# Expert scatters: GpSimd waits for landing after every second unit, for both units

### What does this kernel compute?

```python
def _L0_ffn_ref(h, gate_w, gate_b, w1, b1, w2, b2):
    ...
    T = B * L                                          # 16384 tokens, D = 64, F = 256, E = 8
    C = max(1, math.ceil(CAPACITY_FACTOR * T / E))     # 2560 slots for each expert
    x = h.reshape(T, D)
    logits = x @ gate_w + gate_b
    probs = jax.nn.softmax(logits, axis=-1)
    idx = jnp.argmax(probs, axis=-1)
    ...
    kept = pos < C
    buf = jnp.zeros((E, C, D), dtype=h.dtype).at[idx, pos_safe].set(x, mode='drop')
    hmid = jax.nn.relu(jnp.einsum('ecd,edf->ecf', buf, w1) + b1[:, None, :])
    ybuf = jnp.einsum('ecf,efd->ecd', hmid, w2) + b2[:, None, :]
    y_tok = ybuf[idx, pos_g] * (prb * kept)[:, None]
```

### What does the change do?

The wait for landing moves. After every second unit (an odd `local`) GpSimd waits for the scatters of the unit before and of this unit, and adds one to `y_free` for each. After the other units it waits for nothing. The two waits behind the last unit are gone. The order in which units are given free, and their number, stay.

```diff
@@ -532,12 +532,11 @@
                         else:
                             with pool.If(held > P * (UT * b + tiles[0])):
                                 scatter(tiles)
-                    if not (isinstance(k, int) and k == 0 and local < LAG):
-                        landed((b - LAG) % NU)
+                    if local % 2 == 1:
+                        landed((b - 1) % NU)
+                        landed(b)
 
             each_pair(pool, pair)
-            for n in range(LAG):
-                landed((NU - LAG + n) % NU)
 
         @block.scalar
         def _(act):
```

### What does the profiler show before the change?

The page is one execution under the profiler, slowest core; times in us unless marked ns, Lnnn a source line. Parts: engine busy times, 40 slices in busy tenths (PEclk is TensorE's granted clock), DMA queues, the critical chain, the costliest instruction groups (busy, mean ns, idle before and its releaser), DMA issues.

```text
span 465.5 us, 5284 instructions
## 1 busy us (share of the span) xinstructions
PE 272.2 (58%) x1503; PEld 191.0 (41%) x1503; DVE 249.7 (54%) x691; ACT 152.5 (33%) x275; POOL 229.8 (49%) x235
## 2 busy tenths in 40 slices
PE   8687555266656549270038898708396284569361
PEld 5566454255645548170014454404153042335151
DVE  5788393485847485824003588414374143248852
ACT  2363315033331514030005667313262233235200
POOL 0106747247474757576773433756427474741300
PEclk9576566565666665555559999867598575759877
DMA  7992201103000000000027133103031030100099
GB/s 233 413 413 86 71 12 43 42 14 100 12 14 7 14 10 14 12 15 12 14 60 129 32 69 85 40 20 80 15 83 42 17 77 26 33 13 7 8 351 370
DMA packets 39096, 36.16 MB, mean 78 GB/s; under 512 B 29035, under 2 KB 31660, under 8 KB 39074
## 3 DMA queue, kind: packets, MB, share of 16 engines
q1 hardware_dynamic: 29474, 25.71, 18.1%
q0 software_dynamic: 7264, 5.87, 4.6%
q10 hardware_dynamic: 2336, 4.33, 2.4%
HBM read 16.23 MB, written 21.36 MB: 81 GB/s over the span
## 4 chain that ended last, share of the span: by engine, by line
DVE 21%; another core or an unknown queue 21%; PE 18%; issue 14%; ACT 12%; POOL 6%; DMA 5%; SPq 1%; ACTq 0%; POOLq 0%; DVEq 0%
ACT hid L654 7%; PE psD L1208 7%; POOL slot_rows L487 6%; DVE squares L766 3%; DMA x_flat<-token_out 2%; PE psC L1195 2%; PE psX L1195 2%; PE psD L1136 2%; DVE rows L863 2%; DVE mix L884 1%; DMA pix<-in_x_dram 1%; DVE mix L889 1%; DVE x L895 1%; ACT x_flat L639 1%
## 5 line engine op out<-in xcount | busy, mean ns | idle before, releaser
L487 POOL DMA_INDIRECT slot_rows<-rows,slots x128 | 127.8, 999 | 94.5 <-DVE slots L918 56.2
L523 POOL DMA_INDIRECT token_out<-ys,meta x94 | 94.9, 1010 | 95.6 <-DVE ys L997 70.3
L977 DVE TENSOR_TENSOR with_b<-psD,b_all 128x256 f32<-128x256 f32 x40 | 17.0, 424 | 88.3 <-remote 60.8
L1208 PE MATMUL psD<-hid,w_in 128*64 128x256 f32 x320 | 50.7, 444 | 8.4 <-ACT hid L654 5.7
L664 ACT COPY yT<-psD 128x256 f32<-128x256 f32 x40 | 15.0, 374 | 106.5 <-remote 67.8
L1218 PE MATMUL psD<-kc,yT 128*128 128x128 f32 x80 | 18.6, 319 | 51.4 <-ACT yT L664 36.8
L766 DVE TENSOR_REDUCE squares<-sq 128x16 f32<-128x1024 f32 x16 | 19.5, 1216 | 27.1 <-issue 14.2
L1218 PEld LDWEIGHTS psD<-kc,yT 128*128 128x128 f32 x80 | 10.7, 159 | 55.5 <-ACT yT L664 38.6
L1208 PEld LDWEIGHTS psD<-hid,w_in 128*64 128x64 f32 x320 | 22.0, 155 | 26.9 <-ACT hid L654 13.0
L1136 PE MATMUL psD<-kc,x1T 128*128 128x128 f32 x128 | 28.0, 407 | 7.3 <-ACT x1T L600 7.3
L1136 PEld LDWEIGHTS psD<-kc,x1T 128*128 128x128 f32 x128 | 26.0, 310 | 10.1 <-ACT x1T L600 6.3
(11 more groups left out here) (175 smaller groups left out, 510.5 us busy)
## 6 DMA issues: line engine op xcount, KB each, us to landing
slot_rows<-empty_row SPq DMA_DIRECT2D x8, 660.0 KB, 8.2
slot_in<-slot_rows SPq DMA_DIRECT2D x7, 660.0 KB
x_in<-in_x_dram SPq DMA_DIRECT2D x8, 512.0 KB
token_out<-zero_row SPq DMA_DIRECT2D x8, 512.0 KB, 10.8
slot_rows<-rows,slots POOLq DMA_INDIRECT x128
w_in<-in_L_ffn_w_dram SPq DMA_DIRECT2D x24, 64.0 KB
token_out<-ys,meta POOLq DMA_INDIRECT x94
x_in<-token_out SPq DMA_DIRECT2D x2, 512.0 KB, 4.0
```

Source lines behind the costliest of these rows:

```text
L487: pool.indirect_dma_start(out=slot_rows, out_offset=bass.IndirectOffsetOnAxis(ap=slots[G.u][:, s:s + 1], axis=0), in_=rows[G.u][:, s, :], ...
L523: pool.indirect_dma_start(out=token_out, out_offset=bass.IndirectOffsetOnAxis(ap=ids[:, UT * b + i, 1:2], axis=0), in_=ys[b][:, i, :], in_ ...
L977: nc.vector.tensor_tensor(with_b2[:], psD[:, 512 * w + 2 * P:512 * w + 2 * P + UT * C].rearrange("p (i c) -> p i c", c=C), b2_all[:, bass. ...
L1208: last = nc.tensor.matmul(psD[a * C:(a + 1) * C, 512 * w:512 * w + 2 * P], w2_in[u][:, half, :], hid[w][:, half, a, :], start=(half == 0), ...
```

### What were the times without the change?

| | before |
|---|---|
| median of three runs | 470.09 us (467.3 to 477.31) |
| the profiled execution: its own time / its span | 467.3 us / 465.5 us |
| PE busy | 272.2 us (58%) |
| VectorE (DVE) busy | 249.7 us (54%) |
| ScalarE (ACT) busy | 152.5 us (33%) |
| GpSimd (POOL) busy | 229.8 us (49%) |
| mean granted TensorE clock | 0.689 of full speed |
| chain that ended last: DVE / another core or an unknown queue / PE / issue / ACT / POOL | 21% / 21% / 18% / 14% / 12% / 6% |

### What happened to the run time?

The kernel now needs 3.6% less time.

| | before | after |
|---|---|---|
| median of twelve runs | 469.97 us (466.14 to 477.31) | 452.75 us (447.05 to 454.7) |
| the profiled execution: its own time / its span | 467.3 us / 465.5 us | 454.7 us / 452.9 us |
| ratio after to before | | 0.9638, 95% interval 0.9589 to 0.9687 |
| PE / VectorE / ScalarE / GpSimd busy | 272.2 / 249.7 / 152.5 / 229.8 us | 263.3 / 250.2 / 152.1 / 228.6 us |
| first scatter's start to last scatter's end, experts' stage | 252.67 to 436.26: 183.6 us | 255.69 to 425.10: 169.4 us |

The kernel is 3.6% faster. In the two profiled executions the spans differ by 12.6 us: the stretch from the first to the last scatter is 14.2 us shorter, it begins 3.0 us later, and what follows it takes 27.8 us in place of 29.2.

A forecast was written before the change was run, and what follows sets the result against it. In the experts' stage GpSimd and the other engines were taken to alternate where they should overlap, both setting the end. Plus 25 us of landing waits, minus 34 us of idle waits: net minus 9, 461 us, range 449 to 478.

The forecast's parts named there:

- about 450 us: Experts' stage: end near 450 us if PE is hardly held any more; no chance of its own given.
- PE being held: Experts' stage: pipeline held in a 16-scatter burst; product ended at 299.65, ScalarE and VectorE went on at 312.30.
- The gain of 34 us: GpSimd, experts' stage: some six waits of 5.7 us for the next unit go, minus 34 us.
- The cost of 25 us: GpSimd: landing waits of 2.3 us for at least 12 pairs, 28 us, about 3 in remaining idle time: plus 25.
- VectorE up to four units ahead and not two: Experts' stage: with bursts of at most 8 scatters, VectorE runs further ahead and GpSimd finds its next unit ready.
- The other side, 490 us: Experts' stage: holding unrelated to burst length, idle stays, most of 28 us added: about 490 us; no chance of its own.

### Why was the prediction right?

I forecast 461 us, 9 us less than before, and 449 to 478 us; it is 452.75 us, 17.2 us less. Direction and mechanism hold, and the size is nearly twice the forecast; half of that miss is spread between executions. I had also named about 450 us, for the case that PE is hardly held any more; the result lies nearer to that than to 461. The forecast spoke of PE being held, but the rows show that PE goes on with its next products and that the others learn of its product late. Point by point:

**The main cause.** Before the change, GpSimd worked through up to 16 scatters without a break, and when a down product of PE ended once four or more scatters of a burst had been begun, PE's increment could come late: five times by 9.2 to 12.65 us, until 1.0 to 2.3 us behind the burst's last scatter. ScalarE and VectorE stood still, so that GpSimd, its burst done, idled again for 4.4 to 5.7 us until VectorE had the next unit. The change breaks each burst after at most eight scatters by waiting until they have landed, 2.2 us as a rule, and no increment is later than 3.9 us; the three latest (2.72 to 3.88 us) came out in such a pause. That the pause does it is shown by the run with the pause alone: with the units given free as before, no increment was later than 5.75 us and the ratio to the kernel before was 0.967 (0.9527 to 0.9813), where the whole change has 0.9638 (0.9589 to 0.9687). Why PE's increment waits on GpSimd's burst stays open.

**The gain of 34 us** (six waits of GpSimd of 5.7 us that go). Measured: GpSimd's waits for a unit went from 70.3 to 36.5 us, 33.8 us less. The sum is right, partly by luck. Five waits behind bursts of 12 and 16 went, 4.4 to 5.7 us each, 26.3 us together; the other 7.5 us or so are a balance of five waits that stayed: 8.6 us became 4.3, 9.9 became 5.3 and 7.4 became 5.5, while 10.3 became 12.7 and 7.0 became 7.5.

**The cost of 25 us** (twelve pairs at 2.3 us less 3 us of overlap) is the term that was mis-sized. One pause takes 2.14 to 2.66 us with one of 3.81 us, so its price of 2.3 us was right. But fourteen pairs hold scatters, and only nine pauses cost anything; the others stand behind the last scatter or fell into time in which GpSimd had to wait for a unit in any case. The nine sum to 21.9 us. With 1.5 us less in the gaps inside bursts, GpSimd's idle time fell by 33.8 - 21.9 + 1.5 = 13.4 us, which is the fall from 95.6 to 82.2 us on the page.

**From 13.4 to 17.2 us.** The two profiled executions differ by 12.6 us, their medians by 17.2 us. The profiled execution before was 2.7 us quicker than its median, and the one after 2.0 us slower than its own; that spread between executions makes up the difference, and I know of no part of the change that does.

**"VectorE up to four units ahead and not two"** was named as a part of the gain. It is none. Ten buffers in place of five, with the bursts left whole, gave 1.0142 (1.0054 to 1.0231) of the time of before, and the five long waits stayed. In the trace before, VectorE's waits for a free buffer come to 0.5 us in one wait, those that are called remote to 60.8 us, most of it waiting for PE's late increments.

**The other side, 490 us,** where the length of a burst had nothing to do with it and only the pauses were added, did not come. It was a fair rival on the cost alone: a pause after each unit, 20 pauses in place of nine, gave 481.5 us beside 481.15 us for before on that chip. There the lateness was all but gone (longest 1.84 us), and the pauses took the gain back. And a wait for the landing of the unit before, with this unit's scatters still queued, left the long waits at up to 12.45 us.

### What carries over to other kernels?

When several engines go on at the same moment and the profile calls the releaser remote, look for the one semaphore that they share and compare the sender's end with that moment; then look at what GpSimd does in between. If GpSimd runs long bursts of indirect DMAs beside a pipeline that PE feeds, a deliberate pause for landing after every eight or so can pay: here nine pauses, most of 2.2 us, removed five latenesses of 9.2 to 12.65 us and left none over 3.9. Count the pauses, for on a GpSimd that sets the pace most of each is paid (eleven more, 26.4 us, made the stretch of scatters 16.5 us longer): nine gained 3.6%, twenty gained nothing.

### What did the runs show of the hardware?

PE's increment of a semaphore can come up to 12.65 us after the end of its product, while GpSimd works on a queue of indirect DMAs; PE itself begins its next products. ScalarE's increment isn't late where I looked: its relu ends at 298.01 (296.74 + 1.27), and PE's product that waits for it begins at 298.06, with GpSimd in the midst of its burst. It isn't only the experts' stage: in the first stage VectorE's wait for PE's logits ended at 87.35 us after 9.2 us of remote wait, with the last of a burst of 16 scatters at 84.13 to 85.11 us. On the chip of the experiments with 481 us for before, these waits of the first stage, which no experiment changed, came to 36.1 to 42.7 us, beside 24.8 us in the kernel before and 29.1 in the kernel after; that may be a part of why the times there are longer. The lateness goes with the burst: longest 1.84 us with four scatters, 3.88 and 5.75 us with eight, 10.98 to 12.65 us with sixteen, and it is there when no row is written. Why the increment waits isn't known. Two things speak against the simple rule that it waits until GpSimd has no scatter left: some end with scatters still in work, among them those of 7.05 us (with no row written) and of 8.31 and 8.68 us (with ten buffers), and many aren't late at all, as three in the kernel after whose products ended with six or seven scatters of a burst begun and which were seen within 0.05 us (at 263.36, 391.11 and 403.33).

GpSimd's sequencer runs ahead of what the rows show. In the kernel after, VectorE went on at 388.52 us, released by L510, while the burst that began at 382.35 had scatters up to 392.39; in the program L510 comes behind all eight. So the rows of scatters tell when the work is done and not when it was issued.

Behind a wait for landing the next scatter starts 2.2 us after the row of the last one has ended, in seven of the nine pauses of the kernel after (2.14 to 2.34 us; the others are 2.66 and 3.81). The Trainium skill, Perfetto Trace Analysis, section DMA Instruction — SWDGE (GPSIMD), says that the profiler's end of such a DMA is when the descriptors have been generated, and not when the data has moved; the seven gaps of 2.14 to 2.34 us agree with that.

The clock differs too. The granted clock over the stretch of the scatters was 0.79 of full speed before and 0.88 after. These are the windows from first to last scatter (us, busy time and count of PE, weight loads, VectorE, ScalarE and GpSimd, then granted clock, DMA share, GB/s), before:

```profile
252.70:436.20 183.50, 123.49 (x760) 68.26 (x758) 93.89 (x311) 76.46 (x159) 94.81 (x94) 0.79 0.18 41
```

and after:

```profile
255.70:425.00 169.30, 122.23 (x762) 68.63 (x760) 95.76 (x318) 76.47 (x159) 94.56 (x94) 0.88 0.19 45
```

Both are mixes of the two levels, 1.2 and 2.4 GHz. In the kernel before, the granted clock was 1.00 from 252.7 to 298.0 us, 0.66 from 298.0 to 299.6 and 0.56 from 299.6 to 302.2, where the first product of a unit took 2.08 us in place of 1.13; ahead of the fall PE had idled 1.59 and 0.73 us, behind an increment that was 2.6 us late. Then PE idled 10.56 us in the long wait, and from 312.7 to 318.3 us it was 0.50, with 1.98 us for the eight matmuls of a down product in place of 1.08. So the clock fell before the long wait and was low behind it. PE's busy time in the stretch hardly changes (123.5 and 122.2 us), and GpSimd sets the pace after the change. With the pause alone the clock over the whole execution was hardly higher than before (0.696 to 0.718 beside 0.692 to 0.709), and the ratio was 0.967 all the same. So I take the clock as a consequence of the shorter waits; that is argued, and its share of the gain wasn't measured.
